# A sandwich of two attentions and a mixture of experts: opening chain in groups of four tiles, unit 0's rows ahead of its table, first maxima moved within SBUF, lead 14 to 16

**Profiler page.** The page is one execution under the profiler, slowest core; times in us unless marked ns, Lnnn a source line. Parts: engine busy times, 40 slices in busy tenths (PEclk is TensorE's granted clock), DMA queues, the critical chain, the costliest instruction groups (busy, mean ns, idle before and its releaser), DMA issues.

```text
span 919.4 us, 22092 instructions
## 1 busy us (share of the span) xinstructions
PE 811.6 (88%) x8629; PEld 303.7 (33%) x8629; DVE 753.8 (82%) x1196; ACT 636.8 (69%) x1266; POOL 245.5 (27%) x548
## 2 busy tenths in 40 slices
PE   5269999999999999999999999999999999756770
PEld 2013333333333333333332223322332322246670
DVE  5469988899999998879899998899999899056544
ACT  6027777777776777777788988899989899721221
POOL 4110413201000415322300552341003110005773
PEclk9559999999999999999999999999999999967995
DMA  3655445465455455455313343232312231101123
GB/s 96 188 157 173 131 148 163 150 198 174 163 173 180 131 157 171 136 161 168 105 54 109 108 129 100 73 109 74 86 55 58 60 92 34 39 24 32 50 47 97
DMA packets 69468, 104.65 MB, mean 114 GB/s; under 512 B 15845, under 2 KB 45861, under 8 KB 69365
## 3 DMA queue, kind: packets, MB, share of 16 engines
q1 hardware_dynamic: 62805, 68.31, 26.3%
q10 hardware_dynamic: 5088, 31.92, 9.7%
q0 software_dynamic: 1472, 3.02, 1.4%
HBM read 84.19 MB, written 18.87 MB: 112 GB/s over the span
## 4 chain that ended last, share of the span: by engine, by line
PE 69%; DVE 10%; DMA 6%; POOL 5%; issue 4%; ACT 4%; SPq 2%; ACTq 0%; POOLq 0%; DVEq 0%
PE bank L1286 23%; PE bank L1305 20%; PE bank L1312 12%; PE bank L1266 7%; DVE unit_max L1003 4%; ACT prob_mem L901 4%; DMA prob_mem<-tokens,gather_u 2%; POOL moe_out L795 2%; PE bank L1349 2%; PE bank L1239 1%; POOL prob_mem L784 1%; DVE no_use L999 1%; DVE stats L946 1%; DMA maxima_rows<-max_rows 1%; PE bank L1234 1%
## 5 line engine op out<-in xcount | busy, mean ns | idle before, releaser
L901 ACT ACTIVATE prob_mem<-bank 128x512 f32<-128x512 f32 x1024 | 556.6, 597 | 144.7 <-PE bank L1312 120.8
L1266 PE MATMUL bank<-k_rows,q_rows 56*128 56x512 bf16 x1024 | 326.2, 392 | 21.1 <-DMA k_rows<-k_parts 12.0
L1305 PE MATMUL bank<-q_rows,k_rows 59*128 59x512 bf16 x1024 | 332.4, 385 | 10.9 <-DMA k_rows<-k_parts 5.7
L999 DVE CUSTOM_DVE_ANT_1 no_use<-bank,w_moe 128x1024 bf16<-128x1024 f32 x256 | 305.6, 1219 | 36.5 <-PE bank L1266 33.5
L1286 PE MATMUL bank<-prob_mem,v_ring 128*32 128x256 f32 x4096 | 320.5, 386 | 7.7 <-issue 6.6
L1003 DVE TENSOR_REDUCE unit_max<-bank 128x1 f32<-128x1024 f32 x256 | 297.2, 1216 | 16.6 <-PE bank L1266 15.0
L694 POOL CAST max_parts<-unit_max 128x8 bf16<-128x8 f32 x64 | 12.2, 190 | 562.2 <-DVE unit_max L999 319.3
L1305 PEld LDWEIGHTS bank<-q_rows,k_rows 59*128 59x128 bf16 x1024 | 80.9, 93 | 241.7 <-issue 115.1
L1286 PEld LDWEIGHTS bank<-prob_mem,v_ring 128*32 128x32 f32 x4096 | 102.6, 109 | 152.8 <-ACT prob_mem L901 62.6
L1312 PE MATMUL bank<-skew_mem,pick 96*32 96x512 bf16 x1664 | 138.2, 389 | 0.0
L1266 PEld LDWEIGHTS bank<-k_rows,q_rows 56*128 56x128 bf16 x1024 | 76.9, 93 | 31.5 <-DVE unit_max L999 14.3
(11 more groups left out here) (177 smaller groups left out, 529.2 us busy)
## 6 DMA issues: line engine op xcount, KB each, us to landing
w_moe<-bias_rows ACTq DMA_DIRECT2D x31, 960.0 KB, 5.6
q_rows<-q_parts SPq DMA_DIRECT2D x252, 48.0 KB
k_rows<-k_parts SPq DMA_DIRECT2D x126, 96.0 KB
skew_mem<-bias_parts SPq DMA_DIRECT2D x32, 378.0 KB, 4.2
unit_sums<-o_ring SPq DMA_DIRECT2D x63, 128.0 KB, 2.6
w_moe<-in_L_ffn_w_dram SPq DMA_DIRECT2D x16, 256.0 KB, 3.1
q_parts<-prob_mem SPq DMA_DIRECT2D x8, 384.0 KB, 3.1
k_parts<-prob_mem SPq DMA_DIRECT2D x24, 128.0 KB, 2.7
```

The lines of the kernel that those rows point to most:

```text
L901: nc.scalar.activation(prob[:, kb, half * N:(half + 1) * N], b_bank(("exp", exp_no(n, kb, half))), ACT.Exp).then_inc(exp_done, 1)
L999: nc.vector.tensor_tensor_reduce(out=no_use[:, qb % 2, :].rearrange("p (k c) -> p k c", k=QB), in0=scores.rearrange("p (k c) -> p k c", k= ...
L1266: return nc.tensor.matmul(sa_slot(QB * m + qb)[:, f, :], q_rows[rows, m % SLOTS, qb * P:(qb + 1) * P], k_rows[rows, m % SLOTS, f * N:(f + ...
L1305: return nc.tensor.matmul(b_bank(("exp", exp_no(n, kb, f))), k_rows[rows, n % SLOTS, kb * P:(kb + 1) * P], q_rows[rows, n % SLOTS, f * N:( ...
```

**Old kernel.**

| | before |
|---|---|
| time, median of 3 (lowest to highest) | 919.82 us (918.73 to 923.82) |
| the profiled execution: its time, its span | 921.84 us, 919.4 us |
| busy PE, DVE, ACT, POOL | 811.6, 753.8, 636.8, 245.5 us |
| share of PE in the chain that ended last | 69% |
| A scores L1266, x1024 | 326.2 us, mean 392 ns |
| maxima L999, x256 | 305.6 us, mean 1219 ns |
| busy PE in tenths, 40 slices | 5269999999999999999999999999999999756770 |
| granted TensorE clock in tenths | 9559999999999999999999999999999999967995 |

**Computes.**

```python
# x: (2, 1024, 128); 16 heads of 8; _layernorm without weights
def attn(x, w_in, offsets, amplitudes, sharpness):        # first attention
    k, v, q = split(x @ w_in.T)
    bias[h, i, j] = sum_k amp[h, k] * exp(-abs(sharp[h, k]) * (offsets[h, k] - (i - j))**2)
    logits = q @ k.T / sqrt(8) + bias
    return softmax(logits) @ v
def ffn(x):                                               # second attention, then experts
    x = x + msa(layernorm(x, ln1_w, ln1_b), w_qkv, w_proj)
    return x + moe_top1(layernorm(x, ln2_w, ln2_b), gate_w, gate_b, w1, w2)   # 8 experts
x = x + layernorm(attn(layernorm(x), ...))
x = x + layernorm(ffn(layernorm(x)))
```

**Change tried.** The first layer norm, its reciprocal roots, the transposes and the copies run in two groups of four tiles each, where the roots and the normalised tiles were made for all eight before PE started. The bias parameters are loaded by ScalarE's queue, and a small exponential runs first on ScalarE; several constants move from GpSimd to VectorE. The parts of heads 0 and 1 are stored first, in three transfers, and rows of unit 0 wait for these alone; the parts of the other heads follow later. ScalarE's queue issues unit 0's rows ahead of its table. GpSimd splits the bias after the last low part. Unit 0's maxima go from SBUF straight to the rows, three transfers on each of two queues, with no trip through DRAM. Before the loop 14 blocks of A scores run instead of 16, and steps 4 and 6 of unit 0 each take two blocks, so that the lead is 16 again from there. The maxima of unit 1 are transposed after step 4 of unit 0, not after step 2. The rows of unit 2 are loaded ahead of the first maxima on their queue, and TensorE waits for them only at the step that first uses them. Tables are loaded with weaker waits.

```diff
-        MAX_AT = 2
+        EARLY = 14
+        TWICE = (4, 6)
+
+        def ahead(step):
+
+            first = EARLY + step + sum(s < step for s in TWICE)
+            return [divmod(i, QB) for i in range(first, first + 1 + (step in TWICE)) if i < NU * QB]
+
+        def max_at(n):
+            return 2 if n else 4
...
-            if n % H == 0:
-                queue.wait_ge(parts_stored, 16 * 8 * (n // H + 1))
+            if n == 0:
+                queue.wait_ge(first_stored, 16 * 3)
+            elif n == 2 or n % H == 0:
+                queue.wait_ge(parts_stored, 16 * (8 * (n // H) + 4))
...
+        def first_maxima(queue, f):
+
+            for t in range(3):
+                queue.dma_start(q_rows[f * HP + KR + t:f * HP + KR + t + 1, 0, f * N:(f + 1) * N],
+                                max_rows[t * QB + f * TG:t * QB + (f + 1) * TG, 0, :]).then_inc(mrow_loaded[0], 16)
+
+        def maxima_landed(n):
+            return 32 * (n // 2 + 1) + (64 if n % 2 == 0 else 0)
...
-                    for n, v in enumerate((offsets, amplitudes, sharpness)):
-                        sp.dma_start(bias_par[:, n, :], v.rearrange("(t h) k -> (h k) t", t=2)).then_inc(bias_loaded, 16)
...
+            def first_parts():
+
+                sp.wait_ge(part_lo, 3)
+                sp.dma_start(qp_dram[0][0:2, :, :, 0:L].rearrange("h d t n -> (h d) t n"), parts[0:2 * DH, 0]).then_inc(first_stored, 16)
+                sp.wait_ge(part_lo, 4)
+                for h in range(2):
+                    sp.dma_start(kp_dram[0][h, :, :, 0:L].rearrange("t d n -> d t n"),
+                                 parts[h * DH:(h + 1) * DH, 1]).then_inc(first_stored, 16)
+
+            def other_parts():
+
+                sp.dma_start(qp_dram[0][2:H, :, :, 0:L].rearrange("h d t n -> (h d) t n"), parts[2 * DH:P, 0]).then_inc(parts_stored, 16)
+                for t in range(3):
+                    sp.dma_start(kp_dram[0][2:H, t, :, 0:L], parts[2 * DH:P, 1, t]).then_inc(parts_stored, 16)
...
-                sp.wait_ge(mrow_stored, 16 * (n + 1))
+                sp.wait_ge(mrow_stored, 16 * n)
...
-            store_parts(0, 0)
             sp.wait_ge(bias_out, 1)
             for c in range(4):
                 sp.dma_start(bias_dram[:, c * N:(c + 1) * N], bias_row[VM * c:VM * c + H, :]).then_inc(bias_stored, 16)
-            store_parts(0, 1)
+            first_parts()
             rows_of(sp, 0, (0,))
-            rows_of(sp, 1, (0,))
             sp.wait_ge(bias_split, 4)
             for c in range(4):
                 sp.dma_start(bp_dram[:, :, c * N:(c + 1) * N], bias_parts[VM * c:VM * c + H]).then_inc(bias_parts_stored, 16)
+            rows_of(sp, 1, (0,))
+            other_parts()
             sp.wait_ge(bias_parts_stored, 16 * 4)
             skew_of(sp, 0)
-            maxima_of(0)
+            rows_of(sp, 2)
+            sp.wait_ge(max_copied, 1)
+            first_maxima(sp, 0)
             skew_of(sp, 1)
-            rows_of(sp, 2)
             rows_of(sp, 3)
...
+            for gi in range(2):
+                ts = group(gi)
+                pool.wait_ge(ln_aggr, TG * (gi + 1))
+                chain(nc.gpsimd.tensor_scalar(rstd[:, ts], meanvar[:, ts, 1], EPS, None, ALU.add))
+                nc.gpsimd.tensor_tensor(rstd[:, ts], rstd[:, ts], halves[:, 0:TG], ALU.pow).then_inc((first_rstd, ln_rstd)[gi], 1)
...
             pool.wait_ge(bias_out, 1)
+            pool.wait_ge(part_lo, 4)
             nc.gpsimd.tensor_copy(bias_parts[:, 0, :], bias_row).then_inc(bias_split, 1)
...
+            for n, v in enumerate((offsets, sharpness, amplitudes)):
+                act.dma_start(bias_par[:, (0, 2, 1)[n], :], v.rearrange("(t h) k -> (h k) t", t=2)).then_inc(
+                    bias_loaded if n else offsets_loaded, 16)
+            act.wait_ge(warm_ready, 1)
+            nc.scalar.activation(warm[:, 1:2], warm[:, 0:1], ACT.Exp)
             act.wait_ge(consts_ready, 1)
-            act.wait_ge(bias_loaded, 48)
+            act.wait_ge(offsets_loaded, 16)
             for t in range(2):
...
             act.wait_ge(bias_stored, 16 * 4)
+            rows_of(act, 0, (1,))
             row = bias_dram[0:1, 0:TAW]
             for lo, hi, landed in ((0, L, tab_first), (L, TAW, tab_loaded[0])):
                 act.dma_start(bias_tab[:, 0, lo:hi], bass.AP(row.tensor, row.offset + lo, [[1, P], [1, hi - lo]])).then_inc(landed, 16)
-                if lo == 0:
-                    rows_of(act, 0, (1,))
             rows_of(act, 1, (1,))
             table_of(act, 1)
...
             maxima_out(0, max_t(0))
-            act.wait_ge(max_done, QB)
+            act.wait_ge(max_copied, 1)
+            first_maxima(act, 1)
...
+            nc.vector.memset(warm[:], 0.0).then_inc(warm_ready, 1)
+            nc.vector.memset(minus[:], -1.0).then_inc(minus_ready, 1)
+            nc.vector.memset(v_ring[:, :, :, DH + 1:VM], 0.0)
+            nc.vector.memset(v_ring[:, :, :, DH:DH + 1], 1.0).then_inc(ones_ready, 1)
             for gi in range(2):
                 dve.wait_ge(x_loaded[gi], 16)
                 stats_of(0, 0, gi * TG, (gi + 1) * TG, x_res)
-            aggr_of(0, 0, 0, TB)
-            dve.wait_ge(bias_loaded, 48)
+                aggr_of(0, 0, gi * TG, (gi + 1) * TG)
+            dve.wait_ge(bias_loaded, 32)
             nc.vector.tensor_scalar(neg_sharp[:], bias_par[:, 2, :], -1.0, None, ALU.mult).then_inc(sharp_ready, 1)
             dve.wait_ge(sharp_ready, 1)
             nc.vector.tensor_tensor(neg_sharp[:], neg_sharp[:], bias_par[:, 2, :], ALU.min).then_inc(sharp_ready, 1)
-            apply(0, 0, x_res, norm)
+            for gi in range(2):
+                dve.wait_ge((first_rstd, ln_rstd)[gi], 1)
+                for t in range(gi * TG, (gi + 1) * TG):
+                    nc.vector.tensor_scalar(norm[:, t, :], x_res[:, t, :], meanvar[:, t, 0:1], rstd[:, t:t + 1],
+                                            ALU.subtract, ALU.mult).then_inc(ln_done[0], 1)
+            for gi in range(2):
+                dve.wait_ge(first_tp, gi + 1)
+                nc.vector.tensor_copy(feat_b[:, gi * N:(gi + 1) * N], reversed_tiles(bank[:, gi, :])).then_inc(first_feat, 1)
...
-            for m in range(2):
-                for qb in range(QB):
-                    block_max(m, qb)
+            for i in range(EARLY):
+                block_max(i // QB, i % QB)
             for n in range(NU):
                 for kb in range(QB):
                     if by_dve(n, kb, 1):
                         add_bias(n, kb)
-                    if n + 2 < NU:
-                        block_max(n + 2, kb)
+                    for m, qb in ahead(QB * n + kb):
+                        block_max(m, qb)
...
-            pe.wait_ge(ln_done[0], TB)
-            for gi in range(2):
+            for gi in range(2):
+                pe.wait_ge(ln_done[0], TG * (gi + 1))
...
-            rows_ready(0)
-            for qb in range(QB):
-                block_a(0, qb)
-            rows_ready(1)
-            for qb in range(QB):
-                block_a(1, qb)
-                if qb == 1:
+            pe.wait_ge(bias_out, 1)
+            for i in range(EARLY):
+                if i % QB == 0:
+                    rows_ready(i // QB)
+                block_a(i // QB, i % QB)
+                if i == QB + 1:
                     maxima_t(0, max_t(0))
             pe.wait_ge(pick_ready, 1)
 
             for n in range(NU):
-                m = n + 2
-                pe.wait_ge(mrow_loaded[n % 2], 32 * (n // 2 + 1))
+                pe.wait_ge(mrow_loaded[n % 2], maxima_landed(n))
                 if stage_of(n) == 0:
                     pe.wait_ge(skew_loaded[n % 3], 16 * (n // 3 + 1))
-                if m < NU:
-                    rows_ready(m)
                 for kb in range(QB):
+                    here = ahead(QB * n + kb)
+                    if here and here[0][1] == 0:
+                        rows_ready(here[0][0])
...
-                        if m < NU:
+                        if here:
+                            m, qb = here[0]
                             if f == 0:
-                                sa_free(QB * m + kb)
-                            ins = scores_a(m, kb, 1 - f)
-                    if m < NU:
+                                sa_free(QB * m + qb)
+                            ins = scores_a(m, qb, 1 - f)
...
+                    for m, qb in here[1:]:
+                        if qb == 0:
+                            rows_ready(m)
+                        block_a(m, qb)
```

More of the change, by code:

```diff
@@ L89, in sandwich_kernel @@
         halves = sb("halves", [P, TB])
+        warm = sb("warm", [P, 2])
         w_moe = sb("w_moe", [P, E, 2 * HID])
@@ L202, in sandwich_kernel @@
         x_loaded = [sem(f"x_loaded{g}") for g in range(G)]
+        offsets_loaded = sem("offsets_loaded")
         bias_loaded = sem("bias_loaded")
+        warm_ready = sem("warm_ready")
         w_in_loaded = sem("w_in_loaded")
@@ L228, in sandwich_kernel @@
         ln_aggr = sem("ln_aggr")
```

(34 more changed lines are left out.)

**Forecast.** TensorE bounds the running loop, so only an earlier loop start gains: 11.3 us earlier, less 1.6 us for two blocks inside the loop and 0.5 us of waiting, gives 9.2 us. Forecast 910.6 us, range 906.5 to 915.

**Effect.** Change in run time: -0.42%.

The changed kernel takes 917.23 us (median of 20 runs) against 920.05 us before (20 runs). The ratio is 0.9958, with a 95% interval of 0.994 to 0.9976: faster by 0.4%, about 3.9 us by the ratio (the two medians alone differ by 2.8 us). The profiled execution spans 915.0 us against 919.4 us.

What follows compares the result with a forecast made beforehand.

Steps and rivals of the forecast that it cites:

- Opening: VectorE's maxima begin about 4 us earlier: Before the loop: layer norm in halves and fewer parts stored first let VectorE's maxima begin some 4 us earlier.
- The two terms behind the 4 us: Opening: about 2.3 us from roots and normalised tiles in halves, about 2 us from storing two heads' low parts alone.
- the table's second part, counted at nothing: Opening: this transfer, landing 4.63 us after leaving, now stands behind unit 0's rows, so no gain was counted for it.
- The loop starts at 47.3 us, when block 14 may be written: Loop start: first maxima land about 46 us, unit 2's wait is gone, block 14 decides; 11.3 us earlier.
- The direct transfer saves the 4.26 us store: Before the loop: the first maxima skip a 4.26 us store and should land at about 46 us.
- Fourteen blocks instead of sixteen bring the loop forward by two times 1.14 us: Before the loop: 14 blocks of A scores instead of 16 take two times 1.14 us away.
- The two blocks inside the loop and the later maxima cost 2.1 us: Unit 0: two blocks moved inside give back 1.6 us; waiting for unit 1's maxima, transposed later, gives back 0.5 us.
- The slow stretch of the clock moves along unchanged: Loop opening: the stretch at clock 0.58, PE busy 11.19 of 11.35 us, moves with the loop's start unchanged.
- The strongest rival: SyncE's queue holds bias skew or maxima to some 55 us, 4 us stall at unit 1: about 919 us; no separate chance.

**Why the prediction was wrong.**

The prediction was right that the kernel gets faster, and wrong in how much: it forecast 9.2 us and 910.6 us, and 3.9 us came (ratio 0.9958, 917.23 us).

**Main cause.** The loop started 4.0 us later than forecast because the first maxima waited in SyncE's queue behind the rows of unit 2, which themselves waited for stores. The rows may be issued only when the parts of the other fourteen heads have landed in DRAM, at 41.74 us; for the last six microseconds before that SyncE's queue did nothing, and up to 39 us the DMA engines were full (a busy share of 0.99 or more in each window from 30 to 39 us). Ten issues of rows follow, and then the maxima, at 46.76 us, though they had been copied at 42.5. These 4.0 us, and 1.5 us lost late in the profiled run (last point below), are the 5.3 us between the gain forecast and the gain measured, to within 0.2 us. Two kernels show it. With the maxima put ahead of these rows, the loop started at 46.26 instead of 51.29 us, but TensorE then stood 6.68 us waiting for the rows, and the ratio stayed at 0.9955 (0.9932 to 0.9977). With the rows of unit 2 made free of the other heads' parts and issued ahead of those parts, the wait before the loop fell from 5.15 to 0.84 us, no stall followed in the first unit, the time from the copy of the maxima to unit 0's end (the first copy of sums) fell from 30.0 to 25.8 us, though the copy itself came 2.3 us later, and the ratio was 0.9914 (0.9885 to 0.9942).

**Point by point.**

- *Opening: VectorE's maxima begin about 4 us earlier.* This held. The first maxima were copied at 42.23 us instead of 46.74, 4.5 us earlier, and this is about all that remained: from that copy to unit 0's end it took 30.8 us before and 30.0 us after. The two terms behind the 4 us were off, and others made up for them, which was luck: with the work in halves TensorE began 1.1 us sooner, or 1.9 us if the slower load of x is allowed for, not 2.3; the stores of the parts landed in 2.75 instead of 4.17 us, 1.4 us sooner, not 2; the table's second part, counted at nothing, took 0.9 us longer to land (5.49 instead of 4.63 us); and from TensorE's first transposes to the issue of the last store it took 11.9 instead of 15.2 us.
- *The loop starts at 47.3 us, when block 14 may be written.* This step failed. Block 14 was written from 45.53 us on, even sooner than forecast, but the loop started at 51.29 us, 4.0 us late. The prediction counted when the maxima are made and how long a transfer takes, and not when the queue is free to issue it; it also called the wait for unit 2's rows gone. It was not gone: its place had moved from the loop's start to the loop's third step, and the queue's order hid it behind the maxima.
- *The direct transfer saves the 4.26 us store.* Mis-sized. From first issue to loop start the direct way took 4.5 us and the way through DRAM, put back in the same place of the changed kernel, 5.5 us: 1.0 us. Three issues of 1 KB cost 1.99 us of the queue alone.
- *Fourteen blocks instead of sixteen bring the loop forward by two times 1.14 us.* Failed with the wait in the queue. VectorE's blocks did not end last, so there was nothing to bring forward. With 16 blocks again, the loop started 8.7 us after the maxima were copied, no later than with 14 (9.1 us), and the ratio was 0.9937 (0.9916 to 0.9958), which overlaps with that of the change.
- *The two blocks inside the loop and the later maxima cost 2.1 us.* Right as a sum: from loop start to unit 0's end it took 20.9 us instead of 18.9, and 18.9 again with 16 blocks; no run separates the two terms of 1.6 and 0.5 us.
- *The slow stretch of the clock moves along unchanged.* It held roughly. In the six kernels whose loop ran on without a stall the granted clock went from 0.5 (1.2 GHz) to 1.0 (2.4 GHz) between 8.4 and 10.2 us after the loop's start; before, 9.5 us, and after the change, 10.0 us. The Trainium skill, "TensorE: Matmul & The Clock Gate", Part 1, says that the throttled state is the default and that activity releases it. On the release the traces agree: the return followed the loop's start, with TensorE busy for 9.95 of 10.11 us, and not the sparse blocks ahead of it (busy for 8.56 of 26.62 us). In the two kernels whose third step stalled, the clock came back only behind the stall, by 60.5 and 58 us.
- *The strongest rival.* It named the right place, SyncE's queue issuing more ahead of the first maxima, and put too low a weight on it: it had the maxima held back to 55 us, with a stall of 4 us at unit 1, and the chances left 0.12 for no gain over 0.5%, which is what came (0.42%). The loop started between the two, at 51.29 us, and there was no stall at unit 1.
- *Not foreseen: 1.5 us more is lost at unit 43 of the profiled run.* There the maxima of the next unit waited 2.0 us for SyncE's queue and 3.21 us for their store, and the unit took 10.8 instead of 9.3 us. The same unit took 9.3 us before. Stalls of 0.9 to 3.3 us fell at unit 43 in two profiles of changed kernels, at 10, 29 or 55 in others, and in two profiles there was none: that of the kernel before, and that of the one with 16 blocks and the maxima ahead of unit 2's rows. No run isolates what sets them off.

The DMA engines' load has a share in how late the rows land. With the maxima ahead of unit 2's rows and the 960 KB table of unit 3 issued later as well, these rows landed 4.74 us after their last issue instead of 7.52. But the table then met the store of unit 1's maxima, which took 5.73 us, and nothing was won (0.9979, with an interval of 0.996 to 0.9998 that overlaps that of the change). The Trainium skill, "DMA: Bandwidth & Descriptors", Issuing engines are not separate DMA queues, says that transfers started by different engines run on the same 16 DMA engines and interleave. This trace agrees: the table was ScalarE's and the delayed store SyncE's.

What stays open: how much time the early issue of the rows saves, as the intervals around 0.9914 and 0.9958 meet, and in the profiles its lead over the changed kernel was 1.9 us at unit 0's end and 0.8 us at the last unit's, after late stalls in both; and what 16 blocks ahead of the loop would give on top of it, which was not run.

**What to carry to other kernels.**

When a chain in front of a loop is shortened, list for each transfer that the loop's first steps need when its queue is free to issue it and which semaphore its queue waits on ahead of it; a wait that a change "removes" may only be moved two steps on, as here, and behind the one that ends last stands the next. Starting a loop earlier is worth little if its third step needs data that lands at the same time as before: compare the end of the first unit, not its start. Of a set of transfers that must share full DMA engines, ask first for what is needed first, and give the first users' data a store and a semaphore of its own.

**What the runs showed of the hardware.**

A transfer's landing time goes with what else is in flight: the store of 6 KB of maxima took 1.25 us at one place of the kernel before (607.60 us) and 4.26 us in its opening, 3.7 us in the opening of the changed kernel with the maxima put back through DRAM, and 5.73 us next to a 960 KB table. A tiny transfer cost its queue as much as a larger one: three issues of 1 KB took 1.99 us of SyncE's queue, ten issues of rows, of 16 to 96 KB each, about 5 us. And executions of the same opening differ: the copy of the first maxima fell between 42.23 and 44.26 us in kernels whose code up to there is the same.
